# The order of steps on two engines in the first hidden stage of a graph network

## The chip, the cores and the metric

The kernel runs on one core of one Trainium2 chip. The metric is the device time of one launch, in microseconds (us); lower is better.
## The reference

The program is a chain of four networks over 10,000 nodes with 512 features and 5,000 edges, each with a residual: a relational graph network, a mixture-of-experts network, a graph network of four layers, and a quantized feed-forward network. The change lies in the third, in the first of its layers:

```python
def _gine_layer(x, src, dst, edge_attr, eps, We, be, W1, b1, gamma, beta, W2, b2):
    e = edge_attr @ We + be
    m = jax.nn.relu(x[src] + e)
    agg = jax.ops.segment_sum(m, dst, num_segments=x.shape[0])
    h = ((1.0 + eps) * x + agg) @ W1 + b1
    mu = jnp.mean(h, axis=0)
    var = jnp.mean(jnp.square(h - mu), axis=0)
    h = (h - mu) * jax.lax.rsqrt(var + BN_EPS) * gamma + beta
    h = jax.nn.relu(h)
    return jax.nn.relu(h @ W2 + b2)
...
x = x + _L1_gnn_ref(_layernorm(x, axis=-1), edge_index, edge_weight1, ...)
```

The hidden stage computes `((1 + eps) * x + agg) @ W1 + b1` for one layer, with `agg` already summed per edge and gathered per node. For the first layer alone its `x` is the layer norm of the input rows, which the stage works out itself.

## The kernel before

`hidden_phase` runs once per layer. The rows come in 40 groups (`NG`) of 256 rows, two tiles of 128; the last group has 16 rows. The matrix product is made in three parts, so that two rounded parts of each operand stand for the full precision: 3 x 16 matmuls of 256 columns per group. For the first layer (`normal` true, the tensor `hT_first`) the steps of a group g are:

- SP `load(g)`: 512 KB of rows into `xin`, one of two buffers, once group g-2 is transposed.
- DVE `row_statistics(g)`: mean and variance of each row (L158, L162, L169).
- POOL `rstd(g)`: the root of the variance (L177), then one indirect gather of `agg` for each tile (L1891). There are three `agg` buffers, so a gather waits for the `mix` three tiles earlier. In POOL's order the gathers of a group stand behind its root.
- DVE `shift(g)`: the bias of the normalization (L1963).
- ACT `norm(g)`: normalizes the rows in place (L1936).
- DVE `mix(g)`: `(1 + eps) * x + agg`, one instruction per tile (L1974).
- PE `turn_rows(g)`: 8 transposes into PSUM (L1911).
- ACT `high(g)` (L1073) and DVE `low(g)` (L1079): the two rounded parts.
- PE `product(g)`: 48 matmuls (L706 to L708).
- ACT `evacuate(g)`: four instructions that add `b1` and write `hT` (L1931).
- DVE `statistics(g)`: four instructions over `hT` for the batch norm (L1980).

What an engine does in which order is written out by hand. `static_pipeline(stages, count)` takes a list of pairs (lag, step): in round r it runs, for each pair in the order of the list, the step for group r - lag. Each engine has its list; they meet only in semaphores. An engine takes its instructions in the order of its list, and waits at one whose semaphore is not there yet. The lists of PE and POOL, the same before and after the change, are:

```python
static_pipeline([(0, turn_rows), (1, product)], NG)   # PE
static_pipeline([(0, group)], NG)                     # POOL: rstd, then the gathers
```

In the other three layers there is no normalization (`normal` false); DVE's list there is `[(0, mix), (1, low), (2, statistics)]`.

Of the kernel before, what the change touches and what calls it, by code (L numbers as in the profile page):

```python
# [19 lines left out]
NG = -(-N // GROUP)  # L20
# [14 lines left out]
def wait(eng, sem, value):  # L35

    if not isinstance(value, int) or value > 0:
        eng.wait_ge(sem, value)
# [27 lines left out]
def static_pipeline(stages, count):  # L66

    for r in range(count + max(lag for lag, _ in stages)):
        for lag, step in stages:
            if 0 <= r - lag < count:  # L70
                step(r - lag)
# [9 lines left out]
def tiles_of(last):  # L81

    return [(0, REST)] if last else [(t, P) for t in range(TILES)]

def width_of(last):
    return REST if last else GROUP
# [67 lines left out]
def row_stats(eng, s, g, x, bn, mv, last, negated=None):  # L155

    for t, n in tiles_of(last):
        done = eng.bn_stats(bn[0:n, t, :], x[0:n, t, :])  # L158
    done.then_inc(s["stats"], 1)
    wait_apart(eng, s["stats"], g + 1)  # L160
    for t, n in tiles_of(last):
        done = eng.bn_aggr(mv[0:n, t, :], bn[0:n, t, :])  # L162
    done.then_inc(s["aggr"], 1)
    eng.wait_ge(s["aggr"], g + 1)
    n = REST if last else P
    k = 1 if last else TILES
    if negated is not None:
        eng.tensor_scalar(negated[0:n, 0:k], mv[0:n, 0:k, 0], -1.0, None, ALU.mult)
    eng.tensor_scalar(mv[0:n, 0:k, 1], mv[0:n, 0:k, 1], EPS, None, ALU.add).then_inc(s["var"], 1)  # L169
# [899 lines left out]
def split_hi(eng, s, g, q, last, T, xh):  # L1069
    w = width_of(last)  # L1070
    eng.wait_ge(s["T"], g + 1)
    wait(eng, s["M"], g - 1)
    eng.activation(xh[q][:, :, 0:w], T[q][:, :, 0:w], ACT.Copy).then_inc(s["hi"], 1)  # L1073

def split_lo(eng, s, g, q, last, T, xh, xl):
    w = width_of(last)
    eng.wait_ge(s["hi"], g + 1)
    eng.tensor_tensor(xl[q][:, :, 0:w], T[q][:, :, 0:w], xh[q][:, :, 0:w].bitcast(F32), ALU.subtract).then_inc(s["lo"], 1)  # L1079
# [770 lines left out]
def hidden_phase(core, cst, ed, table, eps, b1, w, layer, hT, stats, normal):  # L1850
# [7 lines left out]
    with core.phase("hidden", names) as (s, sbuf, psum):  # L1858
# [14 lines left out]
        with nc.Block() as block:  # L1873
            @block.sync
            def _(eng):
                eng.dma_start(e_t[:, :], eps[bass.ds(layer, 1)].partition_broadcast(P)).then_inc(s["eps"], 16)
                eng.dma_start(b1t[:, :], b1[bass.ds(layer, 1), :].rearrange("one (c p) -> (one p) c", p=P),
                              allow_slow_non_contiguous=True).then_inc(s["b1"], 16)

                def load(g):  # L1880
                    wait(eng, s["T"], g - 1)
                    eng.dma_start(part(xin[g % 2], last(g)), rows(table, g, last(g))).then_inc(ld[g % 2], 16)
                static_pipeline([(0, load)], NG)
# [42 lines left out]
            @block.scalar  # L1926
            def _(eng):
                def evacuate(g):
                    eng.wait_ge(s["M"], g + 1)
                    for o in range(KC):  # L1930
                        m = eng.activation(hT[:, o, at(g)], O[g % 2][:, o, 0:width_of(last(g))], ACT.Identity, bias=b1t[:, o:o + 1])  # L1931
                    m.then_inc(s["ev"], 1)
                def norm(g):
                    eng.wait_ge(s["nb"], g + 1)
                    for t, n in tiles_of(last(g)):
                        m = eng.activation(xin[g % 2][0:n, t, :], xin[g % 2][0:n, t, :], ACT.Identity,  # L1936
                                           bias=nb[g % W][0:n, t:t + 1], scale=rs[g % W][0:n, t:t + 1])
                    m.then_inc(s["nx"], 1)

                def high(g):  # L1940
                    split_hi(eng, s, g, g % 2, last(g), T, xh)
                eng.wait_ge(s["b1"], 16)
                if normal:
                    static_pipeline([(1, high), (0, norm), (2, evacuate)], NG)
                else:
                    static_pipeline([(0, high), (1, evacuate)], NG)

            @block.vector
            def _(eng):
                eng.wait_ge(s["eps"], 16)  # L1950
                eng.tensor_scalar(e_t[:, :], e_t[:, :], 1.0, None, ALU.add).then_inc(s["eps1"], 1)
                eng.wait_ge(s["eps1"], 1)

                def row_statistics(g):
                    eng.wait_ge(ld[g % 2], (g // 2 + 1) * 16)
                    wait(eng, s["nb"], g - W + 1)
                    row_stats(eng, s, g, xin[g % 2], rbn[g % W], mv[g % W], last(g))

                def shift(g):
                    n, k = (REST, 1) if last(g) else (P, TILES)  # L1960
                    wait(eng, s["nx"], g - W + 1)
                    eng.wait_ge(s["rstd"], g + 1)
                    eng.scalar_tensor_tensor(nb[g % W][0:n, 0:k], mv[g % W][0:n, 0:k, 0], -1.0, rs[g % W][0:n, 0:k],  # L1963
                                             ALU.mult, ALU.mult).then_inc(s["nb"], 1)

                def mix(g):
                    if normal:
                        eng.wait_ge(s["nx"], g + 1)
                    else:
                        eng.wait_ge(ld[g % 2], (g // 2 + 1) * 16)  # L1970
                    for t, n in tiles_of(last(g)):
                        j = g * TILES + t
                        eng.wait_ge(ga[j % R], (j // R + 1) * 16)
                        eng.scalar_tensor_tensor(xin[g % 2][0:n, t, :], xin[g % 2][0:n, t, :], e_t[0:n, :], agg[j % R][0:n, :],  # L1974
                                                 ALU.mult, ALU.add).then_inc(s["mix"], 1)

                def statistics(g):
                    eng.wait_ge(s["ev"], g + 1)
                    for o in range(KC):
                        m = eng.bn_stats(stats[:, o, g, :], hT[:, o, at(g)])  # L1980
                    m.then_inc(s["bn"], 1)

                def low(g):
                    split_lo(eng, s, g, g % 2, last(g), T, xh, xl)
                if normal:
                    static_pipeline([(2, low), (1, shift), (4, statistics), (1, mix), (0, row_statistics)], NG)
                else:
                    static_pipeline([(0, mix), (1, low), (2, statistics)], NG)

# [611 lines left out]
```

## Time and profile before

| | |
|---|---|
| median of 3 runs | 5040.68 us (5031.52 to 5042.24) |
| the profiled execution | 5031.52 us, its span 5029.7 us |
| granted clock, mean over the span | 0.882 |
| PE busy | 4295.5 us, 85% |
| DVE busy | 2923.0 us, 58% |
| ACT busy | 2067.1 us, 41% |
| POOL busy | 1228.9 us, 24% |
| first layer's hidden stage | about 2390 to 2752 us |
| last layer's hidden stage | about 4302 to 4557 us |

A row of the timeline gives the start, the duration, the engine, the line, what is written and read, and how many instructions are merged (x8). Brackets give how long the engine had been idle before it, and what released it. Matmuls are pipelined: a row's duration reaches from start to end of one, and the next starts before. A busy share is an average over stages that have different limits, so each stage is read by its own rows.

### The profile page before, as it was taken

The page shows a single profiled execution, that of the slowest core. Times are in us where ns is not written, and L with a number is a line of the kernel's source. Part 1 is how long each engine was busy: PE and PEld are TensorE (multiplying, and loading weights), DVE is VectorE, ACT ScalarE, POOL GpSimd, SP SyncE. Part 2 cuts the span into 40 slices and gives each one's busy share as a digit, 9 for nine tenths or more (in the row PEclk, how much of TensorE's full clock was granted, in tenths as well). Part 3 has the DMA queues.
Part 4 walks back from the last instruction along what each step waited for, and adds up shares of the span by engine and source line. Part 5 has one row for each costly group of instructions (what it writes and reads, how often), then busy time and mean ns, then how long its engine had stood idle before and what let it go on. Part 6 is the DMA issues. An engine that isn't in the chain of part 4 may idle for free. (4 is left out here: it accounts for less than half of the span.)

```text
span 5029.7 us, 66898 instructions
## 1 busy us (share of the span) xinstructions
PE 4295.5 (85%) x22921; PEld 3474.2 (69%) x22921; DVE 2923.0 (58%) x6293; ACT 2067.1 (41%) x3479; POOL 1228.9 (24%) x1228
## 2 busy tenths in 40 slices
PE   7859979699897818876787998989989898898967
PEld 3438868588786716652687866988579885897845
DVE  5557734476686665545566435554455444556877
ACT  1222223222344603225444754347543575334556
POOL 2431123111440006765232013310233003330010
PEclk9979989899998856667899999999899999999965
DMA  9972257522998816666333236532555226554676
GB/s 351 400 268 74 74 198 247 191 74 69 344 407 295 272 22 128 130 100 209 122 122 95 88 147 221 161 97 96 185 193 160 89 92 235 162 161 126 185 184 181
DMA packets 488328, 874.25 MB, mean 174 GB/s; under 512 B 103599, under 2 KB 144159, under 8 KB 487275
## 3 DMA queue, kind: packets, MB, share of 16 engines
q1 hardware_dynamic: 307735, 532.49, 31.1%
q0 software_dynamic: 110592, 227.24, 16.3%
q10 hardware_dynamic: 69736, 111.10, 6.4%
q8 instruction: 152, 2.49, 0.2%
q14 instruction: 113, 0.93, 0.1%
HBM read 567.44 MB, written 301.98 MB: 173 GB/s over the span
## 5 line engine op out<-in xcount | busy, mean ns | idle before, releaser
L1891 POOL DMA_INDIRECT hidden_agg<-edge_sums,edge_where x316 | 333.4, 1055 | 581.2 <-DVE hidden_xin L1974 456.6
L706 PE MATMUL hidden_O<-hidden_xh,layer_hi_inner 128*128 128x256 f32 (+1 forms) x1280 | 367.9, 287 | 0.0
L2060 DVE TENSOR_TENSOR output_y<-output_O,output_b2t 128x1024 f32<-128x1024 f32 x120 | 145.4, 1212 | 382.8 <-PE output_O L708 382.8
L708 PE MATMUL hidden_O<-hidden_xl,layer_hi_inner 128*128 128x256 f32 (+1 forms) x1280 | 361.3, 282 | 0.0
L707 PE MATMUL hidden_O<-hidden_xh,layer_lo_inner 128*128 128x256 f32 (+1 forms) x1280 | 361.1, 282 | 0.0
L1749 POOL DMA_INDIRECT message_x<-g,edge_partner x120 | 115.1, 959 | 772.0 <-issue 478.9
L1974 DVE SCALAR_TENSOR_TENSOR hidden_xin<-hidden_xin,hidden_eps,hidden_agg 128x512 f32<-128x512 f32 (+1 forms) x316 | 225.4, 743 | 114.8 <-DMA hidden_agg<-edge_sums,edge_where 99.7
L1911 PE MATMUL hidden_T<-cst_ident,hidden_xin 128*128 128x128 f32 (+1 forms) x1264 | 174.0, 282 | 123.6 <-DVE hidden_xin L1974 123.5
L706 PE MATMUL output_O<-layer_hi_inner,output_hh 128*128 128x512 f32 (+1 forms) x632 | 251.7, 398 | 28.7 <-DVE output_hl L2054 28.7
L1931 ACT ACTIVATE hT_inner<-hidden_O,hidden_b 128x256 f32<-128x256 f32 (+1 forms) x320 | 123.8, 470 | 333.8 <-PE hidden_O L708 333.8
L580 PE MATMUL order_cb_ps<-order_basis,order_spread 128*128 128x512 f32 x480 | 232.0, 632 | 31.5 <-DMA order_basis<-in_L_gnn_basis 27.6
L706 PE MATMUL root_O<-root_hi,root_xh 128*128 128x512 f32 (+1 forms) x632 | 254.0, 402 | 0.0
L706 PE MATMUL relation_B<-w_hi,relation_pth 128*128 128x512 f32 x640 | 253.3, 396 | 0.0
L708 PE MATMUL relation_B<-w_lo,relation_pth 128*128 128x512 f32 x640 | 253.2, 396 | 0.0
L707 PE MATMUL relation_B<-w_hi,relation_ptl 128*128 128x512 f32 x640 | 253.1, 395 | 0.0
L707 PE MATMUL output_O<-layer_hi_inner,output_hl 128*128 128x512 f32 (+1 forms) x632 | 251.2, 398 | 0.0
L708 PE MATMUL output_O<-layer_lo_inner,output_hh 128*128 128x512 f32 (+1 forms) x632 | 251.2, 397 | 0.0
L708 PE MATMUL root_O<-root_lo,root_xh 128*128 128x512 f32 (+1 forms) x632 | 247.8, 392 | 0.0
L707 PE MATMUL root_O<-root_hi,root_xl 128*128 128x512 f32 (+1 forms) x632 | 247.4, 391 | 0.0
L706 PEld LDWEIGHTS hidden_O<-hidden_xh,layer_hi_inner 128*128 128x128 f32 x1280 | 243.4, 190 | 0.7 <-DVE hidden_xl L1079 0.6
L707 PEld LDWEIGHTS hidden_O<-hidden_xh,layer_lo_inner 128*128 128x128 f32 x1280 | 243.6, 190 | 0.0
L708 PEld LDWEIGHTS hidden_O<-hidden_xl,layer_hi_inner 128*128 128x128 f32 x1280 | 243.4, 190 | 0.0
(444 smaller groups left out, 12634.0 us busy)
## 6 DMA issues: line engine op xcount, KB each, us to landing
order_basis<-in_L_gnn_basis SPq DMA_DIRECT2D x48, 1280.0 KB, 14.8
g<-output_y SPq DMA_DIRECT2D x117, 512.0 KB, 2.7
hidden_xin<-g SPq DMA_DIRECT2D x117, 512.0 KB
edge_sums<-message_res SPq DMA_DIRECT2D x160, 256.0 KB
edge_sums<-relation_res SPq DMA_DIRECT2D x80, 256.0 KB, 2.0
order_x<-in_x SPq DMA_DIRECT2D x39, 512.0 KB
normed<-order_y ACTq DMA_DIRECT2D x39, 512.0 KB
root_xin<-normed SPq DMA_DIRECT2D x39, 512.0 KB
```

Of the source, the lines that this page charges most:

```text
L580: m = eng.matmul(cb_ps[j % 2][:, :], spread[n][:, k, :], ba_t[i % RING][:, k % UNIT, :], start=k == 0, stop=k == SHARE - 1)
L706: eng.matmul(out, a_hi, b_hi, start=start, stop=False)
L707: eng.matmul(out, a_lo, b_hi, start=False, stop=False)
L708: return eng.matmul(out, a_hi, b_lo, start=False, stop=stop)
L1749: eng.indirect_dma_start(x[t % R][:, :], None, table, bass.IndirectOffsetOnAxis(ap=ed.partner[1][:, t:t + 1], axis=0)).then_inc(ga[t % R], 16)
L1891: eng.indirect_dma_start(agg[j % R][0:n, :], None, ed.sums[1], bass.IndirectOffsetOnAxis(ap=ed.where[1][0:n, c:c + 1], axis=0)).then_inc(g ...
L1911: m = eng.transpose(T[g % 2][:, c, t * P:t * P + n], xin[g % 2][0:n, t, c * P:(c + 1) * P], cst.ident[0:n, 0:n])
L1931: m = eng.activation(hT[:, o, at(g)], O[g % 2][:, o, 0:width_of(last(g))], ACT.Identity, bias=b1t[:, o:o + 1])
L1974: eng.scalar_tensor_tensor(xin[g % 2][0:n, t, :], xin[g % 2][0:n, t, :], e_t[0:n, :], agg[j % R][0:n, :], ALU.mult, ALU.add).then_inc(s["m ...
L2060: eng.tensor_tensor(part(y[q], last), part(O[q], last), b2t[0:n, :].unsqueeze(1).to_broadcast([n, k, D]), ALU.add).then_inc(s["add"], 1)
```

## The change

Two lists change in order, and one lag in them; no instruction is added or removed. On ACT `norm` goes ahead of `high`. On DVE the list begins with `shift` and `row_statistics` in place of `low`, `row_statistics` thereby goes from the end of the round to ahead of `mix`, and `statistics` has a lag of 3 rounds in place of 4. Only the branch for `normal` is touched.

```diff
@@ ACT, hidden_phase @@
                 eng.wait_ge(s["b1"], 16)
                 if normal:
-                    static_pipeline([(1, high), (0, norm), (2, evacuate)], NG)
+                    static_pipeline([(0, norm), (1, high), (2, evacuate)], NG)
                 else:
                     static_pipeline([(0, high), (1, evacuate)], NG)
@@ DVE, hidden_phase @@
                 if normal:
-                    static_pipeline([(2, low), (1, shift), (4, statistics), (1, mix), (0, row_statistics)], NG)
+                    static_pipeline([(1, shift), (0, row_statistics), (2, low), (3, statistics), (1, mix)], NG)
                 else:
                     static_pipeline([(0, mix), (1, low), (2, statistics)], NG)
```

## Rows read from the trace of the kernel before

**Rows 1.** The tile view of `mv`: every `shift` (L1963), durations, first and last start.
```profile
L1963 DVE SCALAR_TENSOR_TENSOR hidden_nb<-hidden_mv,hidden_rs x40: 136/150/161, 2396.9 to 2734.1; 128x2 f32<-128x2 f32 x39, 16x1 f32<-16x1 f32 x1
```

**Rows 2.** Busy time by windows: first layer's, then last layer's hidden stage.
```profile
2500.00:2600.00 100.00, 81.28 (x648) 79.04 (x647) 66.16 (x150) 46.69 (x79) 31.64 (x36) 0.97 0.40 127
4400.00:4500.00 100.00, 100.00 (x856) 100.00 (x854) 57.81 (x105) 37.87 (x77) 33.29 (x31) 1.00 0.52 161
```

**Rows 3.** Waits of PE, DVE and POOL, 2400 to 2730 us: total, times, longest.
```profile
PE hidden_T L1911 <- DVE hidden_xin L1974: 80.9, 36, 17.9
...
DVE hidden_xin L1974 <- DMA hidden_agg<-edge_sums,edge_where: 89.5, 73, 3.6
...
POOL hidden_rs L177 <- DVE hidden_mv L169: 207.2, 38, 5.9
```

**Rows 4.** Timeline of DVE, one turn: start, us, line, out and in.
```profile
2557.37 0.75 DVE L1974 SCALAR_TENSOR_TENSOR hidden_xin<-hidden_xin,hidden_eps,hidden_agg 128x512 f32<-128x512 f32 x1 [0.27 <-DMA hidden_agg<-edge_sums,edge_where]
2558.04 1.28 DVE L158 BATCH_NORM_STATS2 hidden_rbn<-hidden_xin 128x6 f32<-128x512 f32 x2
...
2559.64 0.17 DVE L169 TENSOR_SCALAR hidden_mv<-hidden_mv 128x2 f32<-128x2 f32 x1
2560.37 1.23 DVE L1079 TENSOR_TENSOR hidden_xl<-hidden_T,hidden_xh 128x1024 fp32r<-128x1024 f32 x1 [0.56 <-ACT hidden_xh L1073]
2561.51 0.15 DVE L1963 SCALAR_TENSOR_TENSOR hidden_nb<-hidden_mv,hidden_rs 128x2 f32<-128x2 f32 x1
2561.58 1.40 DVE L1980 BATCH_NORM_STATS2 h_stats<-hT_first 128x6 f32<-128x256 f32 x4
...
2565.91 0.75 DVE L1974 SCALAR_TENSOR_TENSOR hidden_xin<-hidden_xin,hidden_eps,hidden_agg 128x512 f32<-128x512 f32 x1 [0.53 <-DMA hidden_agg<-edge_sums,edge_where]
```

**Rows 5.** Timeline of POOL, the same turn.
```profile
2559.96 0.71 POOL L177 TENSOR_TENSOR hidden_rs<-hidden_mv,cst_half 128x2 f32<-128x2 f32 x1 [5.62 <-DVE hidden_mv L169]
2560.87 1.00 POOL L1891 DMA_INDIRECT hidden_agg<-edge_sums,edge_where  x1 [0.19 <-issue]
2562.18 0.96 POOL L1891 DMA_INDIRECT hidden_agg<-edge_sums,edge_where  x1 [0.30 <-issue]
```

**Rows 6.** SP's issue of the next load, and its queue, 2560.6 to 2562.4.
```profile
2559.31 0.36 SPq L1882 DMA_DIRECT2D hidden_xin<-x  x1
...
q1 hardware_dynamic: 258, 0.50, 73.4%
```

**Rows 7.** Timeline of ACT, the same turn.
```profile
2559.31 1.03 ACT L1073 ACTIVATE hidden_xh<-hidden_T 128x1024 fp32r<-128x1024 f32 x1
2561.70 1.52 ACT L1936 ACTIVATE hidden_xin<-hidden_xin,hidden_nb,hidden_rs 128x512 f32<-128x512 f32 x2 [1.36 <-DVE hidden_nb L1963]
2565.00 1.57 ACT L1931 ACTIVATE hT_first<-hidden_O,hidden_b 128x256 f32<-128x256 f32 x4 [1.78 <-PE hidden_O L708]
```

**Rows 8.** Timeline of PE, the same turn: transposes, first matmul of the product.
```profile
2558.18 1.10 PE L1911 MATMUL hidden_T<-cst_ident,hidden_xin 128*128 128x128 f32 x8 [0.37 <-DVE hidden_xin L1974]
2559.03 0.36 PE L706 MATMUL hidden_O<-hidden_xh,layer_hi_first 128*128 128x256 f32 x1
```

**Rows 9.** Timeline of PE in the first stage: after a stop, and without.
```profile
54.59 6.16 PE L580 MATMUL order_cb_ps<-order_basis,order_spread 128*128 128x512 f32 x10 [3.87 <-DVE order_c_lo L504]
...
61.31 4.46 PE L580 MATMUL order_cb_ps<-order_basis,order_spread 128*128 128x512 f32 x10
...
79.80 1.88 PE L580 MATMUL order_cb_ps<-order_basis,order_spread 128*128 128x512 f32 x4
...
109.57 3.42 PE L580 MATMUL order_cb_ps<-order_basis,order_spread 128*128 128x512 f32 x4 [3.98 <-DMA order_basis<-in_L_gnn_basis]
...
227.67 1.22 PE L615 MATMUL order_l_ps<-order_place,order_ohT 80*128 80x128 f32 x4 [6.44 <-DVE order_junk L484]
228.68 6.09 PE L580 MATMUL order_cb_ps<-order_basis,order_spread 128*128 128x512 f32 x10
```

**Rows 10.** Waits of DVE in the last layer's hidden stage, 4300 to 4550 us.
```profile
DVE h_stats L1980 <- ACT hT_final L1931: 105.0, 38, 3.8
```

## The prediction

> **What bounds the kernel now.** I read three things in order: which stretch the change can touch, what ends the waits there, and one turn of its loop.
>
> The edited lists run only for `normal` true, the first of the four layers. Its stage has one L1963 per group, 40 of them, from 2396.9 to 2734.1 us [rows 1]: (2734.1 - 2396.9) / 39 = 8.65 us per group. A group is 8 transposes and 48 matmuls, 56 PE instructions. The same 56 pass faster in the last layer's hidden stage: 856 in 100 us is 6.54 us per group with PE busy throughout, against 648 in 100 us, 81% busy and a granted clock of 0.97, here [rows 2]. So PE stands about 2 us per group, and the waits [rows 3] say for whom: PE for the `mix` instruction (L1974), `mix` for the gathered sums `agg`, POOL for the row variance (L169).
>
> One turn in time order shows the loop that sets the 8.65 us [rows 4, 5]. `mix` of a group ends at 2557.37 + 0.75 = 2558.12. Only then, for it stands last in DVE's round, `row_statistics` of the next group runs, to 2559.81. POOL waits for that, takes the root (2559.96 to 2560.67), and issues the two gathers, to 2562.18 + 0.96 = 2563.14. The second lands in time for `mix` at 2565.91, which is 2.77 us later, and ends at 2566.66. Turn: 8.54 us. PE is not in this loop.
>
> **The change, part by part.** No instruction is added or removed, and I keep each duration. I follow three edits, each to what it waits for. Let 0 be the end of the second `mix` of group r-2.
>
> *`row_statistics(r)` ahead of `mix(r-1)`, `shift` at the head.* This takes statistics, root and first gather out of the old loop: POOL gets its variance a round earlier, and the wait for `agg` before `mix`, 89.5 us in 73 waits [rows 3], should vanish. POOL's queue then holds: root, gather of tile 0 (its `agg` buffer is free once group r-2 is mixed), gather of tile 1 (waits for the first `mix` of group r-1), then the next root. Tile 1's gather has most of a round to land, where it needs 0.96 + 2.77 us. What is late next is the load. `xin` has two buffers, so SP may load group r only when group r-2 is transposed: issue at 2559.31, 1.19 us after the `mix` that ended at 2558.12 [rows 6]. By 2562.4, 3.1 us after issue, its 0.5 MB have passed. In the old order this lay beside a whole turn. Now: load in at 4.3, statistics 1.77 to 6.1, `low(r-2)` 1.23 to 7.3. A gather of 0.25 MB crossing the load would add at most 0.25 / (0.50 / 1.8) = 0.9 us.
>
> *`norm` ahead of `high` on ACT.* `norm(r-1)` waits for `shift(r-1)`, now first on DVE: from 0.25 to 1.8. `high(r-2)` wants the transposes at 1.2 and so goes from about 1.85 to 2.9, 1.03 us long [rows 7]. `low(r-2)` comes at 6.1, so this costs nothing; the load covers it. Without that cover it would cost 1.85 - 1.2 = 0.65 us.
>
> *`statistics` with lag 3 in place of 4.* This adds the wait that decides. `statistics(r-3)` waits for `evacuate(r-3)`, that for `product(r-3)`, and PE runs `product(r-3)` behind `turn_rows(r-2)`, which begins only at 0. Queued behind `statistics(r-3)` on DVE is `mix(r-1)`, and behind that, in the next round, `shift(r)`, for which ACT's `norm(r)` waits. PE waits for `mix(r-1)` to begin `turn_rows(r-1)`. So the loop closes with PE inside it. With lag 4 the product had been finished one PE turn before. At the full clock, from [rows 4, 7, 8]:
> - `mix` end to first transpose: 2558.18 - 2558.12 = 0.06
> - transposes: 2559.03 - 2558.18 = 0.85
> - product, until ACT starts on it: 2565.00 - 2559.03 = 5.97
> - evacuation 1.57, to 8.45
> - `statistics` 1.40
> - two `mix` 0.75 each, 1.50, with gaps that round to nothing
>
> Sum 11.35, say 11.3 us, against 8.65. The other chain, load and statistics and `low`, is done at 7.3, or 8.2 with a crossing gather, before the 8.45 of the evacuation, so it adds nothing.
>
> It is DVE's order that makes this a loop. The row shows that DVE does not overtake: `shift` (L1963) ran at 2561.51, behind `low`, though the root it needs ended at 2560.67 [rows 4, 5]. The Trainium skill's TensorE: Matmul & The Clock Gate, in the part on engine queue depths, states it as a rule: VectorE's queue is strictly first in, first out, only TensorE's may reorder in part. By that rule the trace agrees and this change is charged the full 11.3 us; with a queue that let `mix` pass, the load chain would be left (10.2 us, below).
>
> *The clock.* PE now stands from the product's end at 6.9 to 11.3, 4.4 us in each turn, against about 2 before. What a stop costs beyond itself is bounded from both sides. Below: nothing, the clock stays at 2.4 GHz. Above: transposes and product all at 1.2 GHz, twice 0.85 + 5.97, 6.8 us more. The nearest rows are three stops early in the kernel [rows 9]. After 3.87 us, ten L580 matmuls took 6.16 us where ten without a stop took 4.46: 1.70 lost. After 3.98 us, four took 3.42 against 1.88: 1.54 lost. After 6.44 us, ten took 6.09, 1.63 lost, and the four L615 ahead of them took 1.22 us, of which half, 0.6, is lost if the clock was at half: 2.2 in all. None of the three came back at the full clock; their mean is 1.8 us. I take 1.8, since 4.4 us lies among these stops. Bounds for my own case: 1.0 (one in two stops is charged) and 2.8.
>
> Turn: 11.3 + 1.8 = 13.1 us. The first group and the last (16 rows) are no full turns: 38 turns x (13.1 - 8.65) = 169 us. On the profiled execution's 5031.5 us that gives 5200.6. That execution is the fastest of three; their median, 5040.7, lies 9.2 above, so I forecast 5210 us, 3.4% slower.
>
> **The rivals.**
> - *The clock stays up.* For: 0.97 was granted here with stops of 2 us. Against: all three stops near 4 us and above lost it. 38 x (11.3 - 8.65) = 101, so 5141 us. It decides if stops of 4.4 us are let pass.
> - *The clock never comes back.* 11.3 + 6.8 = 18.1; 38 x 9.45 = 359, so 5400 us. Against: each of the stops lost under 2.3 us, and the product is longer than that.
> - *The load is the bound.* If `statistics` found its group evacuated: 0.06 + 1.13 + 3.1 + 1.77 + 1.23 + 1.40 + 1.50 = 10.2; 38 x 1.55 = 59, so 5100 us. It decides where the load chain, 7.3, passes the 8.45 of the evacuation, that is with a load over 4.2 us from issue; then it adds to the 11.3 rather than replacing it, so alone it needs a product under 4.8 us.
> - *Faster.* The gather is early, `mix` no longer waits for it, and PE runs as in the last layer at 6.54 us per group: 38 x (6.54 - 8.65) = -80, so 4961 us. For: there DVE waits at L1980 for the evacuation too, 38 times, 105 us in all [rows 10], and PE never stops. Against: there `mix(r)` leads `statistics(r-2)` by two groups, here `mix(r-1)` trails `statistics(r-3)`, so PE has no transposed group in hand. It decides if `mix(r-1)` could start before `product(r-3)` ends. The Trainium skill's Perfetto Trace Analysis, section Optimization Strategy, says to find the gaps of the busiest engine, see what each waits for, and make that dependency start sooner. By that rule the edit, which starts the gather sooner, would give the 4961 us of this rival; the rows above let the stop only change its cause.
> - That the edit has no effect isn't a case: the stage is in the trace and the lists differ. Losses and gains that cancel to within 0.2% would be chance.
>
> **How the numbers follow.** My case 0.68 (5180 to 5248 us by its own bounds 1.0 and 2.8 per turn: 38 x 3.65 = 139 and 38 x 5.45 = 207); clock up 0.14; load bound 0.06; clock never back 0.04; faster 0.06; no difference 0.02. The predicted time is the first's, 5210. The range takes in my case and the clock that stays up, 0.82 together: 5140 to 5260. A difference under 0.2%, about the spread of the three runs shown, can't be told from none. Faster 0.06, same 0.02, slower 0.92.
>
> **What would show it.** In the changed kernel's stage: L1963 every 13.1 us instead of 8.65, the stage some 170 us longer. PE waits for `mix` (L1974) about 4.4 us each group, 170 us in all, against 80.9. The wait of `mix` for `agg` is gone; in its place L1980 waits for ACT's evacuation (L1931), 1 to 2 us per group. The first `row_statistics` instruction (L158) waits for the load some 4 us after the last `mix`. The granted clock of the stage falls from 0.97 to 0.8 or 0.9; at 0.95 and above the first rival is right, at 0.6 the second. L1980 without waits would make the loop wrong, L158 ending after the evacuation would make it the load's. A turn under 8.65 us would refute the whole. All other stages stay as they are.

## The result and the profile after

The changed kernel takes 5227.9 us (median of 4 runs, 5210.4 to 5244.79) against 5041.5 before: a ratio of 1.0373, 95% interval 1.0336 to 1.041. It is slower by 186 us, and 5227.9 lies inside the forecast range of 5140 to 5260, 18 us above the 5210 forecast. The execution profiled after took 5235.5 us.

The tile view of every `shift` in the changed kernel, and its busy time in a window of each stage, as in [rows 1, 2]:

```profile
L1963 DVE SCALAR_TENSOR_TENSOR hidden_nb<-hidden_mv,hidden_rs x40: 139/159/200, 2399.5 to 2917.8; 128x2 f32<-128x2 f32 x39, 16x1 f32<-16x1 f32 x1
...
2500.00:2600.00 100.00, 68.63 (x425) 66.99 (x424) 42.20 (x97) 29.22 (x51) 22.46 (x23) 0.76 0.24 74
4500.00:4600.00 100.00, 100.00 (x853) 100.00 (x853) 57.66 (x106) 37.24 (x75) 32.53 (x31) 1.00 0.51 161
```

(2917.8 - 2399.5) / 39 = 13.29 us per group, 8.65 before. PE is busy 68.6 of 100 us, at a granted clock of 0.76; before it was 81 and 0.97. The last layer's stage runs as it did.

The waits of PE and DVE in the stage, as in [rows 3] (from, to, total, times, longest):

```profile
PE hidden_T L1911 <- DVE hidden_xin L1974: 184.8, 38, 18.3
...
DVE hidden_rbn L158 <- DMA hidden_xin<-x: 220.6, 38, 6.4
DVE h_stats L1980 <- ACT hT_first L1931: 72.8, 36, 2.6
DVE hidden_xin L1974 <- DMA hidden_agg<-edge_sums,edge_where: 2.8, 2, 1.9
```

PE waits for `mix` 185 us, 80.9 before. The wait for `agg` has gone from 89.5 us to 2.8. Two others stand in its place: the load's at L158 and the evacuation's at L1980. Which of them sets the turn can't be read from totals, for the larger one lies inside the other chain. One turn in time order shows it. DVE, as in [rows 4]:

```profile
2602.47 1.40 DVE L1974 SCALAR_TENSOR_TENSOR hidden_xin<-hidden_xin,hidden_eps,hidden_agg 128x512 f32<-128x512 f32 x2
...
2609.83 1.29 DVE L158 BATCH_NORM_STATS2 hidden_rbn<-hidden_xin 128x6 f32<-128x512 f32 x2 [5.89 <-DMA hidden_xin<-x]
...
2611.43 0.17 DVE L169 TENSOR_SCALAR hidden_mv<-hidden_mv 128x2 f32<-128x2 f32 x1
2611.51 1.22 DVE L1079 TENSOR_TENSOR hidden_xl<-hidden_T,hidden_xh 128x1024 fp32r<-128x1024 f32 x1
2614.82 1.41 DVE L1980 BATCH_NORM_STATS2 h_stats<-hT_first 128x6 f32<-128x256 f32 x4 [2.09 <-ACT hT_first L1931]
2616.14 1.40 DVE L1974 SCALAR_TENSOR_TENSOR hidden_xin<-hidden_xin,hidden_eps,hidden_agg 128x512 f32<-128x512 f32 x2
```

ACT, as in [rows 7]:

```profile
2603.97 1.52 ACT L1936 ACTIVATE hidden_xin<-hidden_xin,hidden_nb,hidden_rs 128x512 f32<-128x512 f32 x2 [2.86 <-DVE hidden_nb L1963]
2605.93 1.02 ACT L1073 ACTIVATE hidden_xh<-hidden_T 128x1024 fp32r<-128x1024 f32 x1 [0.43 <-PE hidden_T L1911]
2613.22 1.57 ACT L1931 ACTIVATE hT_first<-hidden_O,hidden_b 128x256 f32<-128x256 f32 x4 [6.27 <-PE hidden_O L708]
```

PE, as in [rows 8]:

```profile
2603.92 1.97 PE L1911 MATMUL hidden_T<-cst_ident,hidden_xin 128*128 128x128 f32 x8 [4.41 <-DVE hidden_xin L1974]
2605.54 0.56 PE L706 MATMUL hidden_O<-hidden_xh,layer_hi_first 128*128 128x256 f32 x1
```

SP's issue of the load, as in [rows 6], and POOL, as in [rows 5]:

```profile
2605.92 0.36 SPq L1882 DMA_DIRECT2D hidden_xin<-x  x1
```

```profile
2603.47 1.24 POOL L1891 DMA_INDIRECT hidden_agg<-edge_sums,edge_where  x1 [3.58 <-DVE hidden_xin L1974]
2611.75 0.72 POOL L177 TENSOR_TENSOR hidden_rs<-hidden_mv,cst_half 128x2 f32<-128x2 f32 x1 [7.05 <-DVE hidden_mv L169]
2612.67 1.00 POOL L1891 DMA_INDIRECT hidden_agg<-edge_sums,edge_where  x1 [0.19 <-issue]
```

`mix` ends at 2602.47 + 1.40 = 2603.87. PE starts at 2603.92, the product at 2605.54, ACT's evacuation at 2613.22, `statistics` at 2614.82, and the next `mix` ends at 2617.54: 13.67 us. All through this chain each step starts within 0.1 us of the end of the one before. The load chain runs beside it: issued 2605.92, in use from 2609.83, L158 to L169, `low` done at 2612.73, and there DVE stands 2.09 us until the evacuation is done. On POOL the root and a gather follow the variance at once, and the gather of tile 1 starts before the end of `mix`, as soon as the first tile is mixed.

The granted clock in three stretches of that turn:

```profile
2600.00:2602.40 2.40, 0.00 (x0) 0.00 (x0) 1.26 (x4) 1.11 (x4) 0.00 (x0) 1.00 0.40 109
2602.50:2609.30 6.80, 5.38 (x25) 5.38 (x26) 1.44 (x4) 2.54 (x3) 1.24 (x1) 0.50 0.33 118
2609.40:2616.10 6.70, 3.78 (x32) 3.57 (x30) 4.12 (x10) 1.57 (x4) 1.72 (x2) 1.00 0.11 39
```

From 2602.5 to 2609.3 TensorE has 1.2 GHz. That stretch covers the transposes and the first part of the product, and from the fifth turn on it comes back in every turn. In both kernels the first turns of the stage, until about 2417 us, run at the lower clock. After that the kernel before has five stretches at 1.2 GHz in the whole stage, each of 3.4 us.

### The profile page after: what moved, and what is told of

It reads as the page before. It is cut to its first block and busy times, and to the rows that moved or that the text cites. A ratio compares the mean times of both kernels' runs of the same rounds, so it can differ in the third digit from the quotient of the medians.

```text
span 5233.7 us, 66898 instructions
## 1 busy us (share of the span) xinstructions
PE 4388.0 (84%) x22921; PEld 3562.7 (68%) x22921; DVE 2921.2 (56%) x6293; ACT 2067.9 (40%) x3479; POOL 1238.6 (24%) x1228
## 5 line engine op out<-in xcount | busy, mean ns | idle before, releaser
L1911 PE MATMUL hidden_T<-cst_ident,hidden_xin 128*128 128x128 f32 (+1 forms) x1264 | 204.9, 316 | 234.8 <-DVE hidden_xin L1974 234.8
L1911 PEld LDWEIGHTS hidden_T<-cst_ident,hidden_xin 128*128 128x128 f32 (+1 forms) x1264 | 171.2, 164 | 250.6 <-DVE hidden_xin L1974 250.2
```

Source lines behind the costliest of these rows:

```text
L1911: m = eng.transpose(T[g % 2][:, c, t * P:t * P + n], xin[g % 2][0:n, t, c * P:(c + 1) * P], cst.ident[0:n, 0:n])
```

## The experiments

All are small edits in the first layer's stage; ratios are to the kernel before, measured beside it on the same chip.

**Lag 4 put back**, in the changed kernel:

```diff
-static_pipeline([(1, shift), (0, row_statistics), (2, low), (3, statistics), (1, mix)], NG)
+static_pipeline([(1, shift), (0, row_statistics), (2, low), (4, statistics), (1, mix)], NG)
```

> The changed kernel with statistics back at lag 4, its place in the list kept. Theory (the lag closes the loop through the product, the evacuation and statistics): the wait of L1980 for ACT vanishes and the load chain is left. Transposes 1.2 to 2.05 us, load 3.1 (before) to 3.9 (the changed kernel's rows), row statistics 1.77, low 1.23, statistics 1.40, mix 1.4: a turn of 10.2 to 11.6 us, 38 turns 60 to 110 us over before, so 5100 to 5155 us. Rival A (the early place of row_statistics alone makes the loss): 13.66 us per turn as in the changed kernel, 5228 us. Rival B (starting the gather sooner pays once the lag is right): under 5041 us.

Measured: 5141.2 us, ratio 1.0174 (1.0132 to 1.0215). Every `shift`, and one turn of DVE:

```profile
L1963 DVE SCALAR_TENSOR_TENSOR hidden_nb<-hidden_mv,hidden_rs x40: 141/154/202, 2411.3 to 2842.1; 128x2 f32<-128x2 f32 x39, 16x1 f32<-16x1 f32 x1
...
2602.26 1.29 DVE L158 BATCH_NORM_STATS2 hidden_rbn<-hidden_xin 128x6 f32<-128x512 f32 x2 [5.38 <-DMA hidden_xin<-x]
...
2603.95 1.22 DVE L1079 TENSOR_TENSOR hidden_xl<-hidden_T,hidden_xh 128x1024 fp32r<-128x1024 f32 x1
2605.08 1.39 DVE L1980 BATCH_NORM_STATS2 h_stats<-hT_first 128x6 f32<-128x256 f32 x4
2606.39 1.40 DVE L1974 SCALAR_TENSOR_TENSOR hidden_xin<-hidden_xin,hidden_eps,hidden_agg 128x512 f32<-128x512 f32 x2
```

A turn is (2842.1 - 2411.3) / 39 = 11.05 us. L1980 starts while `low` ends, with no wait; DVE's only stop is for the load, and from L158 to the end of `mix` it works without a gap. Over half of the loss is gone with the lag put back. What is left is the load chain, which `row_statistics` brings in by standing ahead of `low`, `statistics` and `mix`. The clock has a part in it: the trace has 24 stretches at 1.2 GHz of 3.4 or 6.8 us after the start of the stage. The rival that the early gather pays once the lag is right fell: the kernel is still 1.7% slower than before.

**Only the lag**, in the kernel before:

```diff
-static_pipeline([(2, low), (1, shift), (4, statistics), (1, mix), (0, row_statistics)], NG)
+static_pipeline([(2, low), (1, shift), (3, statistics), (1, mix), (0, row_statistics)], NG)
```

> The kernel before with one edit, statistics at lag 3, every place in the lists as before. Theory: the same loop of transposes, product, evacuation, statistics and mix closes whatever stands elsewhere in the list, so the turn is the changed kernel's 13.3 to 13.7 us and the time 5220 to 5240 us. Rival A (the places make the loss): 8.65 us per turn, 5041 us, with at most a few us more.

Measured: 5235.6 us, 1.0365 (1.032 to 1.0409). Every `shift`, and DVE's wait for the evacuation:

```profile
L1963 DVE SCALAR_TENSOR_TENSOR hidden_nb<-hidden_mv,hidden_rs x40: 140/150/160, 2403.6 to 2926.9; 128x2 f32<-128x2 f32 x39, 16x1 f32<-16x1 f32 x1
...
DVE h_stats L1980 <- ACT hT_first L1931: 169.1, 26, 6.6
```

13.42 us per group, 523.3 / 39, and 6.5 us of each turn DVE stands at L1980. One digit, 4 to 3, makes the whole loss. The two costs don't add: the load chain (11.05 us) lies beside the product's loop (13.3 to 13.7), and the longer one counts.

**Matmuls in PE's stop**, in the changed kernel. They work on the weights alone; their sums go to the half of `O` that the next product clears:

```diff
                     m.then_inc(s["M"], 1)
+                    if normal and g < NG - 2:
+                        wait(eng, s["ev"], g)
+                        for i in range(32):
+                            o = i % KC
+                            eng.matmul(O[1 - q][:, o, 0:GROUP], wh[:, o, 0:P], wl[:, o, 0:GROUP], start=True, stop=True)
```

> The changed kernel with 32 matmuls of 256 columns behind each product, on the two weight tensors and into the free half of O, which the next product overwrites: 32 x 0.12 = 3.8 us in a stop of 4.4 us, so that they hold up nothing. Theory (the loss is 2.65 us per turn of chain and the rest clock): the clock stays at 1.00, the turn is 11.3 to 11.4 us, 38 x 2.7 = 103 us over before, 5140 to 5150 us. Rival (the clock is not what lies between 11.3 and 13.66, but slower steps elsewhere): 13.6 us per turn, 5228 us or more.

Measured: 5143.6 us, 1.0194 (1.0154 to 1.0234). Every `shift` (the lines are 5 further down), a window of the stage, and one `statistics`:

```profile
L1968 DVE SCALAR_TENSOR_TENSOR hidden_nb<-hidden_mv,hidden_rs x40: 141/158/198, 2397.7 to 2831.1; 128x2 f32<-128x2 f32 x39, 16x1 f32<-16x1 f32 x1
...
2500.00:2600.00 100.00, 93.65 (x779) 91.83 (x778) 50.28 (x117) 35.97 (x63) 26.65 (x27) 1.00 0.31 96
...
2603.81 1.41 DVE L1985 BATCH_NORM_STATS2 h_stats<-hT_first 128x6 f32<-128x256 f32 x4 [0.22 <-ACT hT_first L1936]
```

Extra work of no use makes the changed kernel 1.8 points faster: a clock of 1.00 and (2831.1 - 2397.7) / 39 = 11.11 us per group. That is the loop at the full clock; the other 2.2 us of the 13.29 are the clock's. These averages take in the shorter turns at the start. In the steady turns, groups 6 to 35, the transposes take 0.85 us, the product 5.98 and the turn 11.27, against 1.62, 7.66 and 13.65 in the changed kernel: the difference lies in PE's steps. The last row shows another thing: `statistics` waits for the evacuation 0.22 us in place of 2.09, so at the full clock the load chain ends almost together with the product's loop.

**ACT's old list**, in the changed kernel:

```diff
-static_pipeline([(0, norm), (1, high), (2, evacuate)], NG)
+static_pipeline([(1, high), (0, norm), (2, evacuate)], NG)
```

> The changed kernel with ACT's list as before, high ahead of norm. Theory (ACT's order is covered by the load): high may start at the end of the transposes, norm about 1 us later, both done well ahead of what waits for them; the turn stays 13.66 us and the time within 0.3% of the changed kernel's 5228 us. Rival (norm ahead of high delays low): the turn shortens by 0.4 to 0.7 us, 15 to 27 us in all, 5200 to 5213 us.

Measured: 5246.7 us, 1.0381 (1.0328 to 1.0434), the changed kernel's ratio within its interval. Every `shift`, and `high` and `norm` in one turn:

```profile
L1963 DVE SCALAR_TENSOR_TENSOR hidden_nb<-hidden_mv,hidden_rs x40: 141/158/200, 2415.8 to 2937.4; 128x2 f32<-128x2 f32 x39, 16x1 f32<-16x1 f32 x1
...
2611.84 1.02 ACT L1073 ACTIVATE hidden_xh<-hidden_T 128x1024 fp32r<-128x1024 f32 x1 [4.81 <-PE hidden_T L1911]
2612.76 1.51 ACT L1936 ACTIVATE hidden_xin<-hidden_xin,hidden_nb,hidden_rs 128x512 f32<-128x512 f32 x2
```

13.37 us per group. `high` now runs at once and `norm` behind it, done at 2614.27, long before the `mix` that needs it. The edit on ACT costs nothing here, at lag 3.

**Statistics and `low` ahead of `row_statistics`**, at lag 4, in the changed kernel:

```diff
-static_pipeline([(1, shift), (0, row_statistics), (2, low), (3, statistics), (1, mix)], NG)
+static_pipeline([(1, shift), (4, statistics), (2, low), (0, row_statistics), (1, mix)], NG)
```

> The changed kernel with DVE's list as shift, statistics at lag 4, low, row_statistics, mix. Theory (with lag 4 the load chain bounds the turn, and work placed inside the load's time is free): statistics and low fill the load's time, and the chain shrinks to transposes 1.2, load 3.6, row statistics 1.77, mix 1.4, a turn of 8.0 us against the 11.05 of the lag-4 kernel and the 8.65 of before; 38 x -0.65 = -25 us, 5005 to 5035 us. Rival (the load chain isn't what bounds the lag-4 kernel, or the gathers bound this one as they do before): 8.6 to 11 us per turn, 5041 us or more.

Measured: 5082.3 us, 1.0067 (1.0051 to 1.0083). A miss: 9.14 us per group in place of 8.0. Every `shift`; the issue of a load, what waits for it and POOL beside it; the queues' packets from 2605.8 to 2608.0 (q0 carries the gathers, q1 the loads: packets, MB, share):

```profile
L1963 DVE SCALAR_TENSOR_TENSOR hidden_nb<-hidden_mv,hidden_rs x40: 151/161/222, 2406.8 to 2763.2; 128x2 f32<-128x2 f32 x39, 16x1 f32<-16x1 f32 x1
...
2605.85 0.36 SPq L1882 DMA_DIRECT2D hidden_xin<-x  x1
...
2610.49 1.28 DVE L158 BATCH_NORM_STATS2 hidden_rbn<-hidden_xin 128x6 f32<-128x512 f32 x2 [1.91 <-DMA hidden_xin<-x]
...
2604.78 1.01 POOL L1891 DMA_INDIRECT hidden_agg<-edge_sums,edge_where  x1 [0.19 <-DVE hidden_xin L1974]
2606.10 0.96 POOL L1891 DMA_INDIRECT hidden_agg<-edge_sums,edge_where  x1 [0.30 <-issue]
...
q0 software_dynamic: 62, 0.24, 49.6%
...
q1 hardware_dynamic: 3, 0.01, 0.9%
```

The load takes 2610.49 - 2605.85 = 4.64 us from its issue to L158, where the lag-4 kernel had 3.6 to 4.6. Over nine turns it is 4.76 on average, against 3.99 over seven turns there. In the 2.2 us after the issue, 0.24 MB of gathers pass and 0.01 MB of the load: in this order both gathers are issued right beside the load, one 1.07 us ahead of it and one 0.25 us behind. With 4.76 in place of 3.6 the sum of the expectation, 1.2 + 4.76 + 1.77 + 1.4 = 9.13, comes to the 9.14 measured, but in part by chance, for 9.14 takes in short turns at both ends of the stage. A steady turn (groups 6 to 35) has 9.38: the load takes 4.88 there, and it is issued 1.40 us after `mix` in place of 1.2, as the transposes ran at 1.2 GHz in some turns.

**Half of each gather**, in that kernel, with the other half of each `agg` buffer set to zero once, so that half of the sums are left out:

```diff
+m = min(n, P // 2) if normal else n
-eng.indirect_dma_start(agg[j % R][0:n, :], None, ed.sums[1],
-                       bass.IndirectOffsetOnAxis(ap=ed.where[1][0:n, c:c + 1], axis=0))
+eng.indirect_dma_start(agg[j % R][0:m, :], None, ed.sums[1],
+                       bass.IndirectOffsetOnAxis(ap=ed.where[1][0:m, c:c + 1], axis=0))
```

> The reordered kernel (lag 4, row_statistics ahead of mix) with each gather cut to 64 of its 128 rows; the other 64 rows of agg are set to zero once, so half of the sums are left out of the result. Theory (the load took 4.6 us from issue instead of the 3.6 of the lag-4 kernel because two gathers, some 0.5 MB, pass the same queues with it): the load takes 4.0 to 4.2 us from issue and the turn shrinks by 0.4 to 0.6 us from 9.14, 15 to 23 us less in all, at 1.002 to 1.004 of before. Rival (the load's time is its own, whatever else moves): 4.6 us from issue, 9.1 us per turn, 1.007 of before.

Measured: 5053.1 us, 0.999 (0.9969 to 1.0011). Every `shift` (4 lines further down), and a load with its first use:

```profile
L1967 DVE SCALAR_TENSOR_TENSOR hidden_nb<-hidden_mv,hidden_rs x40: 141/161/163, 2413.7 to 2740.0; 128x2 f32<-128x2 f32 x39, 16x1 f32<-16x1 f32 x1
...
2600.92 0.36 SPq L1882 DMA_DIRECT2D hidden_xin<-x  x1
...
2605.12 1.29 DVE L158 BATCH_NORM_STATS2 hidden_rbn<-hidden_xin 128x6 f32<-128x512 f32 x2 [1.47 <-DMA hidden_xin<-x]
```

8.37 us per group, 0.77 less; the load of this turn took 4.20 us, 4.16 on average over nine. The gathers do lengthen the load. The turn gained more than the load, 0.77 against 0.60. Over the steady turns, groups 6 to 35, the gain comes out in two parts: the load 4.88 to 4.17, and from `mix` to its issue 1.40 to 1.24, together 0.87 of the 0.88 by which the turn shrank. The second part goes with the clock: 5 stretches of 3.4 us at 1.2 GHz after the start of the stage, 13 before.

**The gathers ahead of the root on POOL**, in the kernel before:

```diff
 def group(g):
-    if normal:
-        rstd(g)
     for t, n in tiles_of(last(g)):
         gather(g * TILES + t)
+    if normal:
+        rstd(g)
```

> The kernel before, DVE and ACT untouched; on POOL the gathers of a group stand ahead of its root instead of behind. Theory (before is bound by row_statistics, root, gathers, landing, mix): the gathers start a turn earlier and leave the loop. Left are mix end, transposes, high 1.0, low 1.2, norm 1.5 and mix 1.4, in all 6.6 us, and PE's own 6.54 to 6.8 us: a turn of 6.6 to 7.0 us, 38 x -1.65 to -2.05 = -63 to -78, so 4963 to 4985 us at a granted clock of 1.00. Rival (the gathers are late for another reason, the buffers of agg or the queue): 8.6 us per turn, 5041 us.

Measured: 4975.6 us, 0.9854 (0.9832 to 0.9875): faster than both kernels. Every `shift`, a window of the stage, PE's wait for `mix`, and a `mix`:

```profile
L1963 DVE SCALAR_TENSOR_TENSOR hidden_nb<-hidden_mv,hidden_rs x40: 138/151/161, 2398.9 to 2668.7; 128x2 f32<-128x2 f32 x39, 16x1 f32<-16x1 f32 x1
...
2500.00:2600.00 100.00, 97.74 (x822) 96.21 (x821) 81.83 (x189) 58.69 (x103) 44.12 (x45) 1.00 0.49 153
...
PE hidden_T L1911 <- DVE hidden_xin L1974: 26.7, 20, 15.5
...
2608.57 1.42 DVE L1974 SCALAR_TENSOR_TENSOR hidden_xin<-hidden_xin,hidden_eps,hidden_agg 128x512 f32<-128x512 f32 x2 [0.28 <-ACT hidden_xin L1936]
```

6.92 us per group, PE busy 97.7 of 100 us at 1.00. This also tests what bounded the kernel before. `mix` waits for ACT's `norm` now, 0.28 us, and no more for `agg`.

**Both together**, the reordered kernel with the gathers ahead of the root:

> The reordered kernel (shift, statistics at lag 4, low, row_statistics, mix) with the gathers ahead of the root on POOL too. Theory (the load chain bounds the reordered kernel, POOL does not): the same 8.0 us per turn and the same time as the reordered kernel within 0.3%. Rival (the gathers bound it): the turn falls to 6.6 to 7.0 us, 4963 to 4985 us.

Measured: 5061.3 us, 1.0013 (0.9995 to 1.0031), 0.5% under the reordered kernel where 0.3% was allowed, and far above 4975. Every `shift`, DVE's wait for the root, and POOL:

```profile
L1963 DVE SCALAR_TENSOR_TENSOR hidden_nb<-hidden_mv,hidden_rs x40: 140/161/163, 2403.0 to 2747.4; 128x2 f32<-128x2 f32 x39, 16x1 f32<-16x1 f32 x1
...
DVE hidden_nb L1963 <- POOL hidden_rs L177: 59.9, 36, 1.7
...
2606.05 1.23 POOL L1891 DMA_INDIRECT hidden_agg<-edge_sums,edge_where  x1 [5.62 <-DVE hidden_xin L1974]
2607.30 0.72 POOL L177 TENSOR_TENSOR hidden_rs<-hidden_mv,cst_half 128x2 f32<-128x2 f32 x1
```

8.83 us per group. Neither expectation held. The root stands behind the gather of tile 1, which starts only after the first `mix`, so `shift`, and with it `norm`, `high` and `low`, waits for the root, 60 us in all. This DVE chain is now about as long as the load: L158 waits for the load 15.1 us in all in this kernel's stage and 80.7 in the reordered one, and in about half of the turns not at all. The gathers' early start pays 0.5% here and 1.5% in the kernel before, where `shift` stands later in the turn and never waits for the root.

**Lag 3 with the gathers ahead of the root**, in the kernel before:

> The kernel before with the gathers ahead of the root on POOL, and statistics at lag 3. Theory (lag 3 puts the product, the evacuation, statistics and mix in one loop, whatever the gathers do): the turn is 13.3 to 13.7 us as with the gathers behind the root, 5220 to 5240 us, so the same edit that cost 185 us there costs 250 to 265 us here. Rival (with the gathers early the lag costs little): 6.9 to 9 us per turn, 4980 to 5060 us.

Measured: 5241.9 us, 1.0383 (1.0356 to 1.0411):

```profile
L1963 DVE SCALAR_TENSOR_TENSOR hidden_nb<-hidden_mv,hidden_rs x40: 136/150/160, 2414.4 to 2931.9; 128x2 f32<-128x2 f32 x39, 16x1 f32<-16x1 f32 x1
```

13.27 us per group. The loop through the product has the same length whether the gathers come early or late. The same digit takes the ratio from 0.9854 to 1.0383, some 266 us, more than the 189 us that it cost in the kernel before.

## Why the prediction was right

**What bound the kernel before**: row statistics, root, gathers, landing, `mix`. Right. Moving only the gathers out of this chain took the turn from 8.65 to 6.92 us.

**`row_statistics` ahead of `mix`**: the gather leaves the loop, the load is late next. Right: L158 waits for the load 5.8 us on average (220.6 / 38). Its size was low: 3.1 us, to the last packet, was read off a turn in which the load passed alone, and from issue to L158 it was 4.0 on average over six turns of the changed kernel. The crossing gather, allowed for with up to 0.9 us, explains about half: the last packet passes 3.55 us after issue (groups 6 to 36). L158 starts 0.35 us after it, which the prediction left out. That moved nothing, for the load chain had 2.1 us to spare. But it had them only because the clock stretched the product: in the kernel with the added matmuls 0.22 us were left, where the prediction had 8.45 - 7.3 = 1.15.

**`norm` ahead of `high`**: no cost. Right: 1.0381 with the old list put back, 1.0373 without.

**Lag 3 closes the loop through the product.** Right, and it alone makes the loss. The sum at the full clock was 11.3 to 11.35 us; the kernel whose clock stayed up had 11.27 in its steady turns. The difference is in the two `mix`, 1.40 us together rather than 1.50. Its average of 11.11 takes in shorter turns at the start, where no `statistics` is waited for yet.

**The clock.** The direction was right, the term was too small: 1.8 us per turn. The steady turn has 1.62 - 0.85 = 0.77 in the transposes and 7.68 - 5.97 = 1.71 in the product, 2.5 us together, inside the bounds of 1.0 and 2.8. The price was taken from what three early stops had lost, without asking how long the clock stayed down behind each. In the kernel before, behind the first and the third of these stops:

```profile
54.60:57.90 3.30, 3.30 (x4) 1.47 (x5) 0.69 (x1) 0.92 (x2) 0.22 (x2) 0.50 1.04 384
58.00:61.20 3.20, 3.20 (x15) 1.68 (x13) 0.19 (x1) 1.09 (x2) 0.00 (x0) 1.00 0.90 314
...
227.70:231.80 4.10, 4.10 (x8) 2.33 (x9) 2.06 (x5) 0.00 (x0) 1.99 (x2) 0.50 1.05 395
```

PE worked at 1.2 GHz for 3.3 us there and lost 1.7, for 4.1 us and lost 2.2 by the prediction's reckoning, and in the changed kernel for 5.4 us of every turn (2603.9 to 2609.3) and lost 2.5. The third stop was the nearer row. I had expected a clock of 0.8 to 0.9 in the stage; it is 0.76, for the same reason. Why the clock stays down longer in one place than in another, these traces don't show.

**The sum.** 38 turns at 13.1 us gave 169. The stage from first to last `shift` grew by 518.3 - 337.2 = 181 us, and the tail from the last `shift` to the last L1980, which I left out, by 29.2 - 16.9 = 12.3 us more. Medians differ by 186. That the forecast came within 18 us is in part luck: a steady turn takes 13.65 us rather than 13.1, and the first turns, counted as full ones, were shorter (6.0 and 9.7 us), which gave some of it back.

**The rivals.** The clock that stays up (5141) was made by hand and measured at 5143.6, so its price was right and it was not what happened. The load as the bound (5100) is the lag-4 kernel, 5141: its price was too low. A steady turn (groups 6 to 35) took 11.29 us there rather than 10.2, because the load took 4.12 us to L158 and not 3.1, and was issued 1.64 us after `mix` and not 1.19, behind transposes of which part ran at 1.2 GHz. The faster case, and with it the rule of the Trainium skill (Perfetto Trace Analysis, Optimization Strategy: find what the busiest engine waits for and let that start sooner), needs a second look: the edit did start the gather sooner and lost, while the POOL edit did the same thing and won 1.5%. In these runs it paid where the chain named was shortened and no longer one was closed. The rule on the queues (the Trainium skill's TensorE: Matmul & The Clock Gate, engine queue depths) is borne out: `mix` was ready to go from 2612.73 in the turn shown (normalized at 2603.97 + 1.52, its last gather issued by 2604.71) and stood behind `statistics` until 2616.14.

## What to carry to other kernels

In a hand-written order, follow each wait round until it comes back to its own engine, and add up the loop; a lag smaller by one can put the longest engine's whole work into it. What the longest total of waits names need not be what sets the turn: here L158 waited for the load three times as long as L1980 for the evacuation, and only the second counted. When a loop leaves TensorE standing in every turn, price the stop twice, once as time and once in the clock of what follows, transposes too. And an input that comes too late may be cured on the queue that issues it, with the rest left alone.

## What the runs showed of the hardware

With a stop of 4.4 us in each turn TensorE ran at 1.2 GHz for 6.8 us of every 13.67, and 32 matmuls without use in that stop held it at 2.4 GHz and took the kernel from 3.7% to 1.9% over before. With no gather crossing it, a load of 512 KB had its last packet through 3.1 us after issue (kernel before). With one gather crossing (0.22 MB) it took 3.55, with two issued close by (0.49 MB) 4.46, and with those cut to half (0.24 MB) 3.50, each averaged over groups 6 to 36. DVE started on a load some 0.35 to 0.65 us after its last packet.
